# Third attention layer of a graph network: edge tiles taken in pairs, fresh columns of a window copied by ScalarE

**Profile.** One profiled execution on the slowest core, in us unless ns is written; L12 is line 12 of the kernel. 1 busy time (PEld: TensorE's weight loads), 2 busy tenths in 40 slices (PEclk: granted clock), 3 DMA queues, 4 the chain that ended last, 5 costly groups with the idle time before them and its releaser, 6 DMA issues. The chain is left out here.

```text
span 4051.1 us, 53630 instructions
## 1 busy us (share of the span) xinstructions
PE 2312.5 (57%) x14300; PEld 1913.8 (47%) x14300; DVE 2779.6 (69%) x7051; ACT 740.4 (18%) x1954; POOL 2188.3 (54%) x2150
## 2 busy tenths in 40 slices
PE   5710666620036208444665555656555888888877
PEld 4510666510025205334565545655544666666654
DVE  3965888994859644877464564444545888888887
ACT  2100100000000001004464310000012333333331
POOL 0876777786067550255777557777432444444441
PEclk7555555855567655657787777677877999999998
DMA  3001332201023110253444243333235555555541
GB/s 121 6 7 34 100 99 84 64 14 40 9 60 61 23 57 7 83 172 74 105 107 105 75 157 104 105 105 104 71 110 149 156 159 159 155 153 153 158 135 38
DMA packets 298084, 372.66 MB, mean 92 GB/s; under 512 B 121189, under 2 KB 218061, under 8 KB 296397
## 3 DMA queue, kind: packets, MB, share of 16 engines
q0 software_dynamic: 87456, 170.60, 16.2%
q1 hardware_dynamic: 208088, 190.22, 15.9%
q10 hardware_dynamic: 2373, 9.93, 0.6%
HBM read 342.23 MB, written 33.44 MB: 93 GB/s over the span
## 5 line engine op out<-in xcount | busy, mean ns | idle before, releaser
L1546 DVE TENSOR_TENSOR acc<-acc,ps 128x256 f32 x832 | 351.0, 422 | 447.2 <-PE ps L1590 440.0
L1800 POOL DMA_INDIRECT G<-XLD,src_t_sb x368 | 349.9, 951 | 522.6 <-PE ps L2062 438.4
L762 POOL DMA_INDIRECT RECD<-REC,rank_c x416 | 458.4, 1102 | 149.7 <-issue 126.5
L1453 POOL DMA_INDIRECT a_G<-H2D,src_t_sb x416 | 403.8, 971 | 188.9 <-issue 126.5
L1453 POOL DMA_INDIRECT a_G<-WHD,dsts_t x352 | 337.0, 957 | 162.5 <-issue 102.7
L1590 PE MATMUL ps<-a_OH,a_G 128*128 128x128 f32 x1664 | 298.8, 363 | 211.3 <-DMA a_G<-H2D,src_t_sb 203.8
L1590 PEld LDWEIGHTS ps<-a_OH,a_G 128*128 128x128 f32 x1664 | 289.6, 275 | 220.6 <-issue 212.7
L1590 PE MATMUL ps<-HT,a_G 128*128 128x128 f32 x1408 | 250.9, 358 | 161.9 <-ACT a_G L1490 158.0
L1590 PEld LDWEIGHTS ps<-HT,a_G 128*128 128x128 f32 x1408 | 240.2, 268 | 172.6 <-issue 163.9
L2012 PE MATMUL ps<-f_XR,HT 128*128 128x256 f32 x832 | 278.7, 418 | 64.7 <-DMA f_XR<-XRD 64.7
L2060 PE MATMUL ps<-HT,G 128*128 128x128 f32 x1664 | 282.8, 293 | 29.3 <-DVE G L1999 28.7
(11 more groups left out here) (437 smaller groups left out, 4952.9 us busy)
## 6 DMA issues: line engine op xcount, KB each, us to landing
f_XR<-XRD SPq DMA_DIRECT2D x416, 128.0 KB
f_rowb<-LRD SPq DMA_DIRECT2D x104, 256.0 KB, 3.7
sc_lka_picked<-in_src_row_dram SPq DMA_DIRECT2D x26, 512.0 KB
X<-in_src_row_dram SPq DMA_DIRECT2D x26, 512.0 KB
e_lk_row<-DLOW SPq DMA_DIRECT2D x52, 256.0 KB
sc_lka_row<-SLOW SPq DMA_DIRECT2D x34, 256.0 KB, 3.1
lk_row<-SLOW SPq DMA_DIRECT2D x30, 256.0 KB
RECD<-REC,rank_c POOLq DMA_INDIRECT x416, 2.2
```

The lines of the kernel that those rows point to most:

```text
L762: e.indirect_dma_start(out=g.RECD[:, :], out_offset=IOA(ap=g.rank_c[:, j:j + 1], axis=0), in_=REC[:, j, :], in_offset=None).then_inc(lande ...
L1453: e.indirect_dma_start(out=G[:, s, i, :], out_offset=None, in_=table, in_offset=IOA(ap=index[:, t:t + 1], axis=0))\
L1546: e.tensor_tensor(w, w, g.ps[i % BANKS][:, 0:D].rearrange("p (h n) -> p h n", h=2), ALU.add).then_inc(added, 1)
L1800: e.indirect_dma_start(out=G[:, t % RING, :], out_offset=None, in_=g.XLD[:, :], in_offset=IOA(ap=g.src_t[:, t:t + 1], axis=0))\
```

**Timings so far.**

- median of 3 runs: 4050.07 us (4048.01 to 4053.58)
- profiled execution: 4052.79 us, span 4051.1 us
- PE busy in the span: 2312.5 us (57%)
- DVE busy: 2779.6 us (69%)
- ACT busy: 740.4 us (18%)
- POOL busy: 2188.3 us (54%)
- steady part of the third layer, 3700 to 3900 us: PE 178.85, DVE 167.92, ACT 75.09, POOL 87.49 us of 200; granted PE clock 0.98

**Computes.**

```python
def _L3_gnn_ref(x, edge_index, edge_attr, W_l, b_l, W_r, b_r, att, bias):
    x_l = (x @ W_l + b_l).reshape(n, H, C)      # H, C = 8, 32
    x_r = (x @ W_r + b_r).reshape(n, H, C)
    x_j = x_l[src]
    g = jax.nn.leaky_relu(x_r[dst] + x_j, 0.2)
    alpha = jnp.einsum('ehc,hc->eh', g, att) + jnp.log(edge_attr)[:, None]
    amax = jax.ops.segment_max(alpha, dst, num_segments=n)
    ex = jnp.exp(alpha - amax[dst])
    denom = jax.ops.segment_sum(ex, dst, num_segments=n)
    out = jax.ops.segment_sum(x_j * (ex / (denom[dst] + 1e-16))[..., None], dst, num_segments=n)
    return out.reshape(n, H * C) + bias
```

**Modification.** The loops of the four engines go by pairs of tiles, and LAG is 32 instead of 28. GpSimd clears the accumulator once, ahead of its gathers, instead of 26 memsets by VectorE. ScalarE copies columns 1 to 127 of a tile's window from SUM into the accumulator (`copy`), since only column 0 can hold a node of the tile before. VectorE multiplies that one column into `kept` (`keep`) and adds the bank's first column to it (`join`); it weighs two tiles in one instruction (`weigh`). SUM has four banks instead of three, Z three instead of four. TensorE takes the aggregates of a pair before the sums of the newer pair, and the identity matmul of a pair is one of 512 columns instead of two of 256.

```diff
-    QUAD, CH, LAG = 4, F3_CHUNK, 28
+    QUAD, CH, LAG = 4, F3_CHUNK, 32
...
-        Z = [g.ps[0], g.ps[1], g.ps[5], g.ps[6]]
-        SUM = [g.ps[2], g.ps[3], g.ps[4]]
+        kept = sb("kept", [P, 2, 3])
+        Z = [g.ps[0], g.ps[1], g.ps[5]]
+        SUM = [g.ps[2], g.ps[3], g.ps[4], g.ps[6]]
...
+                e.memset(acc[:, :, :], 0.0).then_inc(cleared, 1)
...
-                for t in range(ET + LAG):
-                    c, r = (t - 2) // CH - 1, (t - 2) % CH
-                    if 0 <= c < NC:
-                        if r == 6:
-                            e.wait_ge(gap, c + 1)
-                            e.activation(DE[:, :], DE[:, :], ACT.Exp).then_inc(raised, 1)
-                        if r == 8:
-                            e.wait_ge(w_flipped, c + 1)
-                            if c >= 2:
-                                e.wait_ge(scaled, (c - 1) * CH)
-                                e.wait_ge(gathered, (c - 1) * CH)
-                            e.activation(W[:, c % 2, :], ROWS[:, P:2 * P], ACT.Copy)
-                            if c >= 2:
-                                e.wait_ge(rescaled, (c - 1) * CH)
-                            e.activation(AL[:, c % 2, :], ROWS[:, 400:448], ACT.Copy).then_inc(w_kept, 1)
...
+                e.wait_ge(cleared, 1)
+
+                def copy(n):
+                    e.wait_ge(gathered, n + 1)
+                    if n >= 1:
+                        e.wait_ge(copied, n)
+                    e.activation(acc[:, :, bass.ds(places[n % QUAD] + 1, P - 1)],
+                                 SUM[n % 4][:, 0:3 * P].rearrange("p (k f) -> p k f", k=3)[:, :, 1:P],
+                                 ACT.Copy).then_inc(copied, 1)
+
+                for t in range(0, ET + LAG + 4, 2):
+                    b, c, u = t - LAG - 2, t // CH - 1, t % CH // 2
+                    if 0 <= b < ET:
+                        if b % QUAD == 0:
+                            _, places = nc.values_load_multi_w_load_instructions(
+                                g.base_d[0:1, b:b + QUAD], engines=[mybir.EngineType.Activation],
...
+                        copy(b)
+                    if u == 5 and 0 <= c < NC:
+                        e.wait_ge(gap, c + 1)
+                        e.activation(DE[:, :], DE[:, :], ACT.Exp).then_inc(raised, 1)
                     q, n = t // QUAD + 1, t - LAG + 2 * QUAD
                     if t % QUAD == 0 and q < NQ:
                         near_turned(q)
                     if 0 <= n < ET:
                         near_own(n)
-                    if t % QUAD == 1 and q < NQ:
...
+                        near_own(n + 1)
+                    if t % QUAD == 0 and q < NQ:
                         turn_hot(q)
-                    if n % QUAD == 0 and QUAD <= n <= ET:
-                        spread(n // QUAD - 1)
+                    if t % QUAD == 2 and 0 <= n < ET:
+                        spread(n // QUAD)
+                    if 0 <= b < ET:
+                        copy(b + 1)
+                    if u == 6 and 0 <= c < NC:
+                        e.wait_ge(w_flipped, c + 1)
+                        if c >= 2:
+                            e.wait_ge(scaled, (c - 1) * CH)
+                            e.wait_ge(gathered, (c - 1) * CH)
+                        e.activation(W[:, c % 2, :], ROWS[:, P:2 * P], ACT.Copy)
+                        if c >= 2:
+                            e.wait_ge(rescaled, (c - 1) * CH)
+                        e.activation(AL[:, c % 2, :], ROWS[:, 400:448], ACT.Copy).then_inc(w_kept, 1)
...
-                    e.scalar_tensor_tensor(R[:, t // 2 % 2, :, :], Z[t // 2 % 4][:, :].rearrange("p (i f) -> p i f", i=2),
+                    e.scalar_tensor_tensor(R[:, t // 2 % 2, :, :], Z[t // 2 % 3][:, :].rearrange("p (i f) -> p i f", i=2),
...
-                for t in range(ET + LAG + 1):
-                    a = t - LAG
-                    if t < ACCW // P:
-                        e.memset(acc[:, :, t * P:(t + 1) * P], 0.0).then_inc(added, 1)
-                    if t % 2 == 0 and 2 <= t <= ET:
-                        score(t - 2)
-                    c, r = (t - 2) // CH - 1, (t - 2) % CH
-                    if 0 <= c < NC:
-                        chain(c, r)
-                    if 0 <= a < ET:
-                        if a % QUAD == 0:
+                e.wait_ge(cleared, 1)
+
+                def keep(n):
+                    e.wait_ge(copied, n)
+                    if n >= 1:
+                        e.wait_ge(added, n)
+                    e.tensor_tensor(kept[:, n % 2, :], acc[:, :, bass.ds(places[n % QUAD], 1)],
+                                    AL[:, n // CH % 2, n % CH:48:CH], ALU.mult).then_inc(rescaled, 1)
+
+                def join(n):
+                    e.wait_ge(copied, n + 1)
+                    e.wait_ge(rescaled, n + 1)
+                    e.tensor_tensor(acc[:, :, bass.ds(places[n % QUAD], 1)], kept[:, n % 2, :],
+                                    SUM[n % 4][:, 0:3 * P:P], ALU.add).then_inc(added, 1)
+
+                def weigh(n):
+                    e.wait_ge(w_kept, n // CH + 1)
+                    v = G[:, n % RING:n % RING + 2, 0:D].rearrange("p t (h f) -> p t h f", h=8)
+                    w = W[:, n // CH % 2, :].rearrange("p (h t) -> p t h", t=CH)[:, n % CH:n % CH + 2, :]
+                    e.tensor_tensor(v, v, w[:, :, :, None].to_broadcast([P, 2, 8, D // 8]), ALU.mult)\
+                        .then_inc(scaled, 2)
+
+                for t in range(0, ET + LAG + 4, 2):
+                    b, n, c, u = t - LAG - 2, t - LAG + 2, t // CH - 1, t % CH // 2
+                    if 0 <= b < ET:
+                        if b % QUAD == 0:
                             _, places = nc.values_load_multi_w_load_instructions(
...
-                        at = places[a % QUAD]
-                        first, window = acc[:, :, bass.ds(at, 1)], acc[:, :, bass.ds(at, P)]
-                        e.wait_ge(added, ACCW // P + a)
-                        e.wait_ge(w_kept, a // CH + 1)
-                        e.tensor_tensor(first, first, AL[:, a // CH % 2, a % CH:48:CH][:, :, None], ALU.mult)\
-                            .then_inc(rescaled, 1)
-                    if 0 <= a + 1 < ET:
-                        n = a + 1
-                        e.wait_ge(w_kept, n // CH + 1)
-                        v = G[:, n % RING, 0:D].rearrange("p (h f) -> p h f", h=8)
-                        e.tensor_tensor(v, v, bc_last(W[:, n // CH % 2, n % CH:P:CH], D // 8), ALU.mult).then_inc(scaled, 1)
-                    if 0 <= a < ET:
-                        e.wait_ge(gathered, a + 1)
-                        e.wait_ge(rescaled, a + 1)
-                        e.tensor_tensor(window, window, SUM[a % 3][:, 0:3 * P].rearrange("p (k f) -> p k f", k=3),
-                                        ALU.add).then_inc(added, 1)
-                    if t % 2 == 1 and t < ET:
-                        bend(t - 1)
+                        keep(b)
+                    if 0 <= n < ET:
+                        weigh(n)
+                    if 0 <= b < ET:
+                        join(b)
+                    if 2 <= t <= ET:
+                        score(t - 2)
+                    if 0 <= b < ET:
+                        keep(b + 1)
+                    if t < ET:
+                        bend(t)
+                    if 0 <= b < ET:
+                        join(b + 1)
+                    if 0 <= c < NC:
+                        for r in ((0,), (1, 2), (3,), (4,), (5,), (7,), (), ())[u]:
+                            chain(c, r)
 
...
-                def add_up(t):
-                    z = Z[t // 2 % 4][:, (t % 2) * D:(t % 2 + 1) * D]
-                    e.matmul(z, lhsT=OT[:, t % (2 * QUAD), :], rhs=XR[:, t % (XQ * QUAD), :], start=True, stop=False)
-                    e.matmul(z, lhsT=g.ident[:, :], rhs=G[:, t % RING, 0:D], start=False, stop=True)\
-                        .then_inc(summed, 1)
-
                 e.wait_ge(consts, 1)
-                for t in range(ET + LAG + 1):
...
-                    if t < ET:
-                        q = t // QUAD
-                        if t % QUAD == 0:
-                            e.wait_ge(turned, q + 1)
-                            e.wait_ge(win_in[q % XQ], 64 * (q // XQ + 1))
...
-                        if t % 2 == 0:
-                            if t >= 8:
-                                e.wait_ge(bent, t - 6)
-                            add_up(t)
-                            add_up(t + 1)
-                    c, r = (t - 2) // CH - 1, (t - 2) % CH
+                for t in range(0, ET + LAG, 2):
+                    a, c, u = t - LAG, t // CH - 1, t % CH // 2
                     if 0 <= c < NC:
...
                     if 0 <= a < ET:
-                        e.wait_ge(scaled, a + 1)
+                        e.wait_ge(scaled, a + 2)
                         if a % QUAD == 0:
                             e.wait_ge(hot, a // QUAD + 1)
-                        if a >= 3:
```

(92 more changed lines are left out.)

**Effect.** Change in run time: +3.6%.

The changed kernel takes 4193.72 us (median of 4 runs, 4192.02 to 4194.65) against 4049.04 us for the kernel before on the same chip: ratio 1.0355, 95% interval 1.0337 to 1.0373. It is slower by about 145 us, as forecast in direction, but 4193.7 us lies above the range of 4055 to 4180 us.

A forecast was written before the change was run, and what follows sets the result against it. A closed TensorE-VectorE loop was taken to bound the kernel at 4.9 or 4.6 us a pair against about 4.4. About 192 pairs at +0.4 us gave +77 us, the drain some 10 back: 4120 us, range 4055 to 4180.

The forecast's parts named there:

- a loop between TensorE and VectorE that the new order closes: Steady pairs of the third layer: sums, aggregates, bend and join run end to end, 4.5 us a pair before softmax waits.
- the relief of VectorE: VectorE, steady part: smaller joins, one weighing instead of two and no 26 memsets take away roughly 1 us of a pair.
- the join stands behind the bend: VectorE's last join of a step follows its bend, which waits for TensorE's last sums; bend 0.68 us, join about 0.19.
- The forecast's handover: Between TensorE's sums and next aggregate: bend 0.68 us, join about 0.19 us, tail and handovers put at 0.3 us.
- TensorE's own part of the loop: TensorE's work in a steady pair: sums 1.8 us, and aggregates of two tiles 1.6 us, about 0.8 each without tail.
- The softmax pieces: TensorE waits for a softmax piece four times in eight pairs, adding 0.4 us to a pair's 4.5, giving 4.9.
- a 4.6 that no row supported: Steady part: a pair takes 4.6 us instead of 4.9 if the aggregates run tighter than the records show.
- +0.4 us a pair: Steady part: the excess over about 4.4 us a pair, taken for about 192 pairs as +77 us.
- The ends of the layer: Drain of the third layer: 16 pairs without bends give back some 10 us.
- Clearing the accumulator on GpSimd: VectorE and ScalarE await GpSimd's clearing, which costs about what the dropped memsets save.
- A lower clock for TensorE: TensorE: more idle time may also lower its clock; no size given.
- The way to a faster kernel: Steady part: join and bend overlap more and aggregates pack tightly, 4.2 us a pair, ending near 4005 us; faster 0.15.

**Why the prediction had the direction right and the size wrong.**

The forecast was 4120 us, with a range of 4055 to 4180, from a loop between TensorE and VectorE that the new order closes. The loop is there and costs what slows the kernel; its length was put too low.

**What caused the slowdown.** In the changed kernel TensorE takes the aggregates of an older pair ahead of the sums of the newer one. The aggregates wait for VectorE's last join of the step before. VectorE issues that join only after its bend, and the bend waits for the sums that TensorE did last. So the two engines work in turn: TensorE stands for 1.01 us in a step without a softmax piece and for 1.2 to 1.6 us in a step that begins with one. With the blocks of TensorE's program exchanged, so that the sums come first, and nothing else altered, the kernel took 3915.24 us instead of 4193.72 us, and a pair 3.79 us instead of 5.26 us. The order on TensorE is thus worth 278 us. All else in the change is a gain of 135 us against the kernel before (4050.22 us on that chip). The order costs that much only because bend and softmax pieces stand inside the loop: with the aggregates still first, but VectorE's join ahead of its bend and TensorE's pieces behind its aggregates, the kernel took 3966.11 us.

**That the relief of VectorE would not help: right.** The forecast took about 1 us of a pair from VectorE. In 400 us its busy time fell from 336 us for 180 tiles (3.73 us a pair) to 211 us for 152 tiles (2.78 us a pair), 0.95 us less. In this order it went into VectorE's wait for the sums, which is 432.1 us in the layer.

**That the join stands behind the bend: right.** With the join put ahead of the bend and nothing else altered the kernel took 4097.32 us instead of 4193.72 us, and the aggregate of a step without a softmax piece began right behind the sums. The forecast's handover was good too: 0.68 us of bend, 0.19 us of join and 0.3 us of latencies and matmul tail were forecast. That is 1.17 us. The trace has 1.01 us from the last matmul's end to the next aggregate, and 0.17 us of tail (the last sums of a step take 1.03 us, and where more matmuls follow they start 0.86 us after it).

**TensorE's own part of the loop: mis-sized, and this is the step that failed.** The forecast took 1.6 us for the aggregates of two tiles, from one tile that ran 0.93 us with its tail, less the tail. The two start at 3710.49 and 3711.42, and the sums behind them at 3712.38: 0.93 + 0.96 = 1.89 us. In the kernel before, a tile's aggregate also took 0.86 us or more until the next matmul could begin (3707.44 to 3708.30), a row that the forecast didn't weigh. Sums and tail are 1.99 us, as forecast (1.8 and part of 0.3). So the term was 0.29 us short. Over 192 pairs that is 56 us of the 74 us by which 4120 us fell short of 4193.7 us.

**Then the sum was taken lower twice.** The forecast's terms (sums 1.8, aggregates 1.6, bend 0.68, join 0.19, tail and handovers 0.3) add up to 4.57 us, which it wrote as 4.5. With 1.89 for the aggregates they give 4.86 us; measured are 4.89 (3.88 + 1.01). The softmax pieces were forecast at 0.4 us a pair and are 5.26 - 4.89 = 0.37. Then 4.9 us a pair stood beside a 4.6 that no row supported, and the total was reckoned with +0.4 us a pair, though 4.9 less 4.4 is 0.5. The measured excess is 5.26 - 4.44 = 0.82 us, twice what was used. Of the 0.46 us between the forecast's 4.8 us and the 5.26 us, 0.29 are the aggregates, 0.07 the rounding of the sum and 0.1 the step towards 4.6.

**The ends of the layer: nearly right.** From the first aggregate to the last sums the layer takes 871 us before (3108.36 to 3979.39) and 1016 us after (3109.99 to 4126.05), +145 us. At 0.82 us for each of 192 pairs it would be 157 us; but with LAG at 32 the stretch has 192 pairs against 194 before, and two pairs of 4.44 us less are most of the difference. The start is 1.6 us later, and from the last sums to the end of the run it is 5.6 us shorter (71.7 against 66.1 us), where 10 were forecast. Clearing the accumulator on GpSimd was forecast to cost about what the dropped memsets save. It takes GpSimd 8.4 us and cost next to nothing: TensorE's first matmul of the layer begins at 3070.05 us, at 3070.57 before.

**A lower clock for TensorE: not seen.** From 3300 to 3700 us the granted clock was 0.99 of 2.4 GHz with TensorE busy for 310 us, 0.98 in the kernel before with 355 us, and 1.00 with the sums put first and 400 us. Over the whole run it was 0.737 after and 0.726 before.

**The way to a faster kernel that was named** (bend and join overlap with TensorE, 4.2 us a pair, 4005 us) did not come about in this order, but with the join ahead of the bend and the softmax pieces behind the aggregates: 4.04 us a pair, 3966.11 us.

The Trainium skill, page "TensorE: Matmul & The Clock Gate", section "Step-by-step: what each phase is for", says that TensorE may pull weight loads ahead but leaves matmuls in program order. The trace agrees: during the 1.01 us before the aggregate at 3710.49, matmuls of the next sums, which don't need that join, stood further back in the program and none was issued. The same page of the Trainium skill, section "Architectural detail: the array is 16× 32×32, not 1× 128×128", calls VectorE a strict FIFO. The trace agrees: the inputs of the join at 3715.09 were ready at 3713.55 at the latest (ScalarE's last copy before it ended at 3712.11, VectorE's product into `kept` at 3713.55), VectorE stood idle until the bend's sums came, and the join began only after the bend, which started at 3714.48.

**What to carry to other kernels.**

When two engines hand work to each other in both directions, walk round the loop before moving work: from each wait to the instruction that releases it, and to all that stands ahead of that one in its engine's program. An engine must have work of another stage between producing something and needing the answer to it. Here the same instructions cost 3915 or 4194 us, by whether the sums stand before or behind the aggregates. The loop can be opened on either side: with TensorE's aggregates still first, an earlier join on VectorE and later softmax pieces on TensorE gave 3966 us. A relief of 0.95 us on the other engine can't be seen while the loop is closed, so test an order with the work unchanged before judging the work.

**What the runs showed of the hardware that was not expected.**

A float32 aggregate tile, three short matmuls of 128 columns with three sets of weights, isn't always 0.8 us of TensorE. It is 0.86 us right behind the sums, 0.93 us after a wait for VectorE, and 0.96 us behind another tile (from the tile's first matmul to the next matmul), within 0.01 us in every kernel in which the case comes up. In the kernel before, the weight loads of the tile at 3707.44 begin 0.21 us ahead of it, at 3707.23, and those of the tile behind it begin with it, at 3708.30. The timeline of weight loads in the changed kernel shows a gap of 0.21 us ahead of the loads that follow the eight-column weights of L2079:

```profile
3707.16 0.11 PEld L2079 LDWEIGHTS ps<-HT,f_W 128*8 128x8 f32 x2
...
3707.49 0.30 PEld L2089 LDWEIGHTS ps<-G,ident 128*128 128x128 f32 x2 [0.21 <-issue]
...
3708.02 0.19 PEld L2094 LDWEIGHTS ps<-f_XR,HT 128*128 128x128 f32 x1 [0.24 <-issue]
```

The gap is in all the kernels; what makes it, and whether it makes the second tile longer, wasn't tried. And ScalarE moved 381 columns out of a bank in 480 ns, where VectorE's add of 384 columns to the accumulator took 552 ns.
